# A decoder layer on one core: the order of work between the first and the second attention, batches 16 to 19

## The chip, the core and the metric

The kernel runs on one core of a Trainium2 chip. The core has a matrix engine (TensorE, PE in the profile), three engines for elementwise work (VectorE or DVE, ScalarE or ACT, GpSimd or POOL) and SyncE (SP), which here issues most of the DMAs. Each engine works through its own list of instructions in order, and they meet through semaphores only. The metric is the device time of one execution in microseconds (us).

## What is computed

One pre-norm decoder layer on 16 sequences of 64 tokens with 512 features, in float32:

```python
x = x + attn(layernorm(x))                    # 32 heads of 16, 8 key heads, causal, rotary
x = x + xattn(layernorm(x), ctx, pos, mask)   # 32 heads of 128, 8 key heads, rotary, masked by mask
x = x + ffn(layernorm(x))                     # rows quantized to int8, one 512x512 product
```

The second attention projects its keys and values from `ctx` and its queries from the normalized `x`. Its rotary tables are gathered by `pos`.

## The kernel before

The 1024 tokens are 8 rows of 128 tokens. A float32 product is made of three passes (`passes`, L435 to L437): each operand is split into a high part, rounded by ScalarE (`rounded`, L778), and the rest, subtracted by POOL (`rest_of`, L1087) or by DVE. Queries and keys of the second attention are split in three bfloat16 parts: high (ScalarE), remainder (POOL), middle (ScalarE), lowest (POOL).

The first attention goes through the 16 batches in a software pipeline. On every engine there is a loop `for n in range(B + ...)` with B = 16, unrolled when the program is built; its last iterations, 16 to 19, hold no new batch. They finish the first attention, normalize the rows for the second, and begin the second's first step (key head 0, batches 0 to 7): five projections (keys n = 0, queries n = 1 to 4), each with its rotation. Then comes `step2(0, 0, first=True)`, the rest of this first step, and a hardware loop over the other 15. The order within an iteration is written out by hand on each engine; dictionaries say in which iteration a row is treated:

```python
turns = {..., 17: NT + 4, 18: NT + 5}
norms = {..., 16: NT + 4, 17: NT + 5, 19: NT + 6}
stats = {..., 15: NT + 4, 16: NT + 5, 18: NT + 6}
first_projections = {B - 1: [0], B: [1], B + 1: [2, 3], B + 2: [4]}
```

NT is 8, and the index NT + r is the second normalization of row r, so 2 * NT - 2 is row 6 and 2 * NT - 1 row 7.

One row passes through these steps. The attention output o1 is split (ScalarE `ou_hi`; DVE `out_lo`, L1476), projected by PE (`project_out1`, L435 to L437, output `both`) and added to x by DVE (`add_out1`, L1492). DVE takes mean and variance (`statistics1`, L1354 to L1358), POOL raises the variance to the power -1/2 (`power`, L1103), DVE normalizes (`norm`, L1363), PE transposes (`norm_transpose`, L443), ScalarE copies the high part (`norm_hi`) and DVE subtracts the low part (`norm_lo`, L1372).

One projection (`project2`) passes through these: DVE multiplies by cosine and sine (`turn_first`, which calls `multiply`, L1454 to L1459); the two products are summed by POOL for n = 0 to 2 (`combine`, L1167) and by DVE for n = 3 and 4 (`combine`, L1470); then `high` (ScalarE), `remainder` (POOL), `middle` (ScalarE), `lowest` (POOL). `rot` has two buffers, `rest` three, so a rotation waits for the remainder of the projection two before it. The scores (`scores2`, L649) need the lowest part of all five; row 7's transposes stand on PE between their two halves.

Rows 5, 6 and 7 are normalized into `wo_raw`, the buffer for output weights, so SP loads its last quarter (L406) only when row 7 has been transposed. The split of these weights by ScalarE and POOL then stands ahead of POOL's first normalization of probabilities (`normalize2`, L1255), which PE transposes (L666). `cap_scores` (L1573, L1577) turns the mask, loaded by SP, into a cap for the scores.

Of the kernel before, what the change touches and what calls it, by code (L numbers as in the profile page):

```python
# [30 lines left out]
NT = TOK // P  # L31
# [67 lines left out]
def build(nc, x_in, ctxT_in, pos_in, mask_in, wq_in, wk_in, wv_in, wo_in, qw_in, ws_in, bias_in,  # L99
          const_in, rope_in, out):  # L100
    common, early, late = ExitStack(), ExitStack(), ExitStack()
    with common:
# [329 lines left out]
        def _(pe):  # L432
# [255 lines left out]
            def step2(i, hf, w, first=False):  # L688

                def projection(n):  # L690
                    if hf == 0:
                        pe.wait_ge(w_lo, count(5 * w + 7 + n))
                    project2(i, hf, n)

                if first:
                    pe.wait_ge(ln_lo, 2 * NT - 2)
                    norm_transpose(2 * NT - 2)
                    project_out1(NT - 1)
                else:
                    projection(0)  # L700
                    projection(1)
                    turn_probs2(i - 1, 0)
                    projection(2)
                    turn_probs2(i - 1, 1)
                    projection(3)
                    attend2(i - 1, 0)
                    attend2(i - 1, 1)
                    projection(4)
                    attend2(i - 1, 2)
                    attend2(i - 1, 3)  # L710
                    if hf == 1:
                        pe.wait_ge(wo_lo, count(2 * i + 6))
                    for t in range(NO):
                        project_out2(i - 1, t)
                scores2(i, first)
# [59 lines left out]
        def _(act):  # L775
# [127 lines left out]
            for n in range(B + LAG - 1):  # L903
# [36 lines left out]
                if n == 1:  # L940
                    context_hi(1)
                if n == B + 2:
                    middle(0, 0, 0)
                    high(a2, 0, 0, 1, k2, q2)
# [10 lines left out]
                if n == B + 1:  # L955
                    high(a2, 0, 0, 0, k2, q2)
                if n == B + 3:
                    middle(0, 0, 1)
                    high(a2, 0, 0, 2, k2, q2)
# [11 lines left out]
            def step2(i, hf, first=False, last=False):  # L971
# [9 lines left out]
                if first:  # L981
                    norm_hi(2 * NT - 2)
                else:
                    exponentials(i - 1)
# [17 lines left out]
                if not first:  # L1002
                    values_hi2(i, hf)
# [81 lines left out]
        def _(pool):  # L1085
# [119 lines left out]
            for n in range(B + LAG - 1):  # L1205
# [10 lines left out]
                if 0 <= n - 2 < B:  # L1216
                    if n < B:
                        pool.wait_ge(a1.prob, 2 * n)
                    else:
                        pool.wait_ge(w_lo, NPROJ + n - B + 3)  # L1220
                        pool.wait_ge(ln_rstd, stats[n - 1] + 1)
                    for r in fetches.get(n - 1, []):
                        pool.wait_ge(row_ld[r], 16)
                    value_blocks_lo(n - 2)
                if n == B + 1:
                    combine(0, 0, 0)
                if n == B + 2:
                    remainder(0, 0, 0)
                    combine(0, 0, 1)
                if n in stats:  # L1230
                    power(stats[n])
                if n == B + 2:
                    lowest(0, 0, 0)
                if n == B + 3:
                    remainder(0, 0, 1)
                    combine(0, 0, 2)
                    lowest(0, 0, 1)
                for r in fetches.get(n, []):
                    fetch_rows(r)
                for m in splits_lo.get(n, []):  # L1240
                    piece_rest(m, NPROJ - 1)
                if n == B - 2:
# [21 lines left out]
            def step2(i, hf, w, first=False, last=False):  # L1264
# [14 lines left out]
                remainder(i, hf, 2)  # L1279
# [4 lines left out]
                lowest(i, hf, 3)  # L1284
                remainder(i, hf, 4)
                lowest(i, hf, 4)
                if first:
                    power(2 * NT - 1)
# [50 lines left out]
        def _(dve):  # L1339
# [154 lines left out]
            for n in range(B + LAG - 1):  # L1494
# [57 lines left out]
                if n == B + 2:  # L1552
                    turn_first(2)
# [4 lines left out]
                if n in stats:  # L1558
# [74 lines left out]
            def step2(i, hf, first=False, last=False):  # L1633
# [17 lines left out]
                if first:  # L1651
                    norm_lo(2 * NT - 2)
                    dve.wait_ge(table, NT // 2)
                else:
# [18 lines left out]
                if first:  # L1673
                    add_out1(NT - 1)
                    statistics1(2 * NT - 1)

                    norm(2 * NT - 1)
                    cap_scores()
# [148 lines left out]
```

## Time and profile before

| | |
|---|---|
| three runs | 790.02, 793.06, 793.43 us, median 793.06 |
| profiled execution | 792.09 us, its span from first to last instruction 790.2 us |
| mean granted clock of TensorE | 0.959 of full |
| busy | PE 717.5 us (91%), DVE 585.2 (74%), POOL 545.0 (69%), ACT 364.6 (46%) |

The page's second part cuts the span into 40 slices of 19.8 us; a digit is the busy share in tenths:

```profile
PE   5679999999866899999999999999999999999583
DVE  5884554656856678778778787687787877878987
ACT  4586576657522434444353453452443444435232
POOL 3766636388554877787688687787777878777346
PEclk9879999999998899999999999999999999999795
```

The two slices with a 6 for PE behind the start, 217 to 257 us, hold iterations 17 to 19 and the first step of the second attention. In the timelines a row has start, duration, engine, line, output and inputs; in brackets stands how long the engine sat idle before it and what released it.

### The profile page before, as it was taken

What the parts mean: (1) busy time and instruction counts of PE and PEld (TensorE: products, weight loads), DVE (VectorE), ACT (ScalarE), POOL (GpSimd) and SP (SyncE); (2) the same over time, 40 slices, a digit from 0 to 9 for tenths busy, and PEclk for the clock granted to TensorE, in tenths of its full rate; (3) what the DMA queues carried; (4) which work ended last, traced back from release to release, by engine and by line L of the source; (5) the groups of instructions that cost most, each with busy time, mean ns of one, the idle gap of its engine ahead of it and who ended that gap; (6) DMA issues with size and microseconds to landing.
All of it is one profiled execution on the core that took longest, in us unless ns stands there. A gap on an engine that the chain in (4) does not pass through costs nothing.

```text
span 790.2 us, 14287 instructions
## 1 busy us (share of the span) xinstructions
PE 717.5 (91%) x5150; PEld 589.9 (75%) x5152; DVE 585.2 (74%) x912; ACT 364.6 (46%) x930; POOL 545.0 (69%) x497
## 2 busy tenths in 40 slices
PE   5679999999866899999999999999999999999583
PEld 4569899988755687777878877878778777787451
DVE  5884554656856678778778787687787877878987
ACT  4586576657522434444353453452443444435232
POOL 3766636388554877787688687787777878777346
PEclk9879999999998899999999999999999999999795
DMA  9201120013412211101201012012010110000002
GB/s 330 91 1 41 54 68 28 26 42 107 121 54 91 96 44 52 53 13 66 67 13 66 19 49 78 13 53 80 13 53 20 67 59 13 13 27 2 1 27 80
DMA packets 21969, 43.33 MB, mean 55 GB/s; under 512 B 2096, under 2 KB 10416, under 8 KB 19632
## 3 DMA queue, kind: packets, MB, share of 16 engines
q1 hardware_dynamic: 20496, 39.76, 15.0%
q0 software_dynamic: 1440, 3.15, 1.4%
q8 instruction: 18, 0.29, 0.2%
q14 instruction: 15, 0.12, 0.1%
HBM read 34.51 MB, written 6.29 MB: 52 GB/s over the span
## 4 chain that ended last, share of the span: by engine, by line
PE 63%; DVE 14%; POOL 10%; issue 8%; DMA 2%; ACT 2%; SPq 0%; POOLq 0%; DVEq 0%; ACTq 0%
PE bank L435 17%; PE bank L436 15%; PE bank L437 15%; PE both L682 4%; PE bank L649 3%; POOL wol_sb L1087 3%; PE bank L666 2%; POOL q2l_sb L1087 1%; PE both L435 1%; PE both L437 1%; PE both L436 1%; POOL rest_sb L1087 1%; PE bank L557 1%; POOL s_sb L1255 1%; DVE stat_sb L1354 1%
## 5 line engine op out<-in xcount | busy, mean ns | idle before, releaser
L435 PE MATMUL bank<-xTh_sb,wqh_sb 128*128 128x512 f32 (+1 forms) x320 | 126.3, 395 | 1.9 <-DVE rope_s_sb L1399 1.9
L436 PE MATMUL bank<-xTl_sb,wqh_sb 128*128 128x512 f32 (+1 forms) x320 | 121.8, 381 | 0.0
L437 PE MATMUL bank<-xTh_sb,wql_sb 128*128 128x512 f32 (+1 forms) x320 | 121.5, 380 | 0.0
L435 PE MATMUL bank<-woh_sb,o2h_sb 128*128 128x512 f32 x256 | 105.1, 411 | 2.1 <-DVE o2l_sb L1480 2.1
L436 PE MATMUL bank<-wol_sb,o2h_sb 128*128 128x512 f32 x256 | 102.3, 400 | 0.0
L437 PE MATMUL bank<-woh_sb,o2l_sb 128*128 128x512 f32 x256 | 102.3, 400 | 0.0
L1486 DVE TENSOR_TENSOR x_sb<-x_sb,bank 128x512 f32<-128x512 f32 x64 | 43.9, 687 | 47.3 <-PE bank L437 46.8
L435 PEld LDWEIGHTS bank<-xTh_sb,wqh_sb 128*128 128x128 f32 x320 | 62.3, 195 | 14.1 <-DVE rope_s_sb L1399 2.3
L437 PEld LDWEIGHTS bank<-xTh_sb,wql_sb 128*128 128x128 f32 x320 | 62.4, 195 | 11.8
L436 PEld LDWEIGHTS bank<-xTl_sb,wqh_sb 128*128 128x128 f32 x320 | 62.5, 195 | 9.7
L778 ACT ACTIVATE q2h_sb<-rot_sb 128x512 bf16<-128x512 f32 x64 | 40.3, 630 | 48.0 <-DVE rot_sb L1470 30.9
L435 PEld LDWEIGHTS bank<-woh_sb,o2h_sb 128*128 128x128 f32 x256 | 48.7, 190 | 17.5 <-DVE x_sb L1486 2.7
L1087 POOL TENSOR_TENSOR wol_sb<-wo_raw_sb,woh_sb 128x512 fp32r<-128x512 f32 x36 | 50.3, 1428 | 12.0 <-ACT woh_sb L778 12.0
L1454 DVE TENSOR_TENSOR rot_sb<-bank,cos_sb 128x512 f32<-128x512 f32 x80 | 54.7, 684 | 4.6 <-POOL rest_sb L1087 3.0
L437 PEld LDWEIGHTS bank<-woh_sb,o2l_sb 128*128 128x128 f32 x256 | 48.8, 191 | 11.8
L1103 POOL TENSOR_TENSOR rstd_sb<-rstd_sb,minus_half_sb 128x1 f32<-128x1 f32 x24 | 14.5, 607 | 61.5 <-DVE rstd_sb L1358 61.3
L436 PEld LDWEIGHTS bank<-wol_sb,o2h_sb 128*128 128x128 f32 x256 | 48.9, 191 | 10.5
L965 ACT ACTIVATE s_sb<-s_sb 128x512 f32<-128x512 f32 x32 | 20.1, 632 | 78.0 <-DVE s_sb L1591 78.0
L1480 DVE TENSOR_TENSOR o2l_sb<-both,o2h_sb 128x1024 fp32r<-128x1024 f32 x32 | 39.2, 1225 | 22.1 <-ACT o2h_sb L778 21.6
L1502 DVE TENSOR_REDUCE shift_sb<-bank 128x8 f32<-128x512 f32 x32 | 21.8, 682 | 42.1 <-PE bank L437 42.0
L649 PE MATMUL bank<-k2h_sb,q2h_sb 128*128 128x64 bf16 x256 | 45.8, 196 | 5.8 <-POOL q2l_sb L1087 5.1
L1087 POOL TENSOR_TENSOR rest_sb<-rot_sb,q2h_sb 128x512 f32<-128x512 f32 x32 | 37.4, 1170 | 19.4 <-ACT q2h_sb L778 19.4
(223 smaller groups left out, 2442.5 us busy)
## 6 DMA issues: line engine op xcount, KB each, us to landing
wq_raw_sb<-wq SPq DMA_DIRECT2D x9, 1024.0 KB, 4.8
wo_raw_sb<-wo SPq DMA_DIRECT2D x8, 1024.0 KB, 4.7
v_store<-stage_sb SPq DMA_DIRECT2D x32, 128.0 KB, 1.9
v_raw_sb<-v_store SPq DMA_DIRECT2D x16, 256.0 KB, 2.7
wk_raw_sb<-wk SPq DMA_DIRECT2D x9, 256.0 KB, 2.7
x_sb<-x SPq DMA_DIRECT2D x8, 256.0 KB, 7.3
ctx_raw_sb<-ctxT SPq DMA_DIRECT2D x2, 1024.0 KB, 11.8
wq_raw_sb<-wv SPq DMA_DIRECT2D x8, 256.0 KB, 6.1
```

What stands on the lines that cost most here:

```text
L435: nc.tensor.matmul(o, lhs[0], rhs[0], start=first, stop=False)
L436: nc.tensor.matmul(o, lhs[0], rhs[1], start=False, stop=False)
L437: return nc.tensor.matmul(o, lhs[1], rhs[0], start=False, stop=last)
L649: t = nc.tensor.matmul(o, q2[u][:, bb, 2 * hp:2 * hp + 2, :].rearrange("p j t -> p (j t)"), k2[v][:, bb * T:(bb + 1) * T], start=n == 0, s ...
L682: m = nc.tensor.matmul(OU[b][:, cols], v2[u][rows, t, :], pT2[c][v][rows, t % 2, :, :].rearrange("p a c -> p (a c)"), start=n == 0, stop=n ...
L778: return nc.scalar.activation(o, i, ACT.Copy)
L965: nc.scalar.activation(s, s, ACT.Exp, scale=SCALE2).then_inc(a2.exp, 1)
L1087: return nc.gpsimd.tensor_tensor(o, i, h, ALU.subtract)
L1454: tt(v(r), v(ps[:, :]), cos, ALU.mult).then_inc(a.rot_a, 1)
L1480: tt(by_batch(o2[c][1]), attended, f32(by_batch(o2[c][0])), ALU.subtract).then_inc(a2.ou_lo, 1)
L1486: tt(x[:, r, :], x[:, r, :], SC[t % 2][:, :], ALU.add).then_inc(a2.summed, 1)
L1502: nc.vector.tensor_reduce(shift[:, n % 2, c, :], sc[c], AX.X, ALU.max, negate=True).then_inc(a1.shifted, 1)
```

## The change

It reorders instructions on five lists; what each computes is the same.

- DVE: in iteration 18 the statistics of row 6 come ahead of the second query's rotation; in the first step `norm_lo` of row 6 and the wait for the table move behind row 7's statistics and `cap_scores`, and `norm` of row 7 behind them.
- POOL: the keys' sum moves from iteration 17 to 16, the sums of the first and second query from 18 and 19 to the ends of 17 and 18; remainders and lowest parts move with them, ahead of the powers of row 6. The power of row 7 moves from behind the last lowest part to ahead of the last remainder. Before batch 15's value blocks POOL waits for its keys' sum.
- ScalarE: `high` of the keys comes ahead of row 4's copy, `middle` of keys and first query one iteration sooner, behind the copies of rows 4 and 5; row 6's copy moves behind `high` of the third query.
- PE: the last output projection comes ahead of row 6's transposes.

```diff
--- before.py
+++ after.py
@@ -693,9 +693,9 @@
                     project2(i, hf, n)
 
                 if first:
+                    project_out1(NT - 1)
                     pe.wait_ge(ln_lo, 2 * NT - 2)
                     norm_transpose(2 * NT - 2)
-                    project_out1(NT - 1)
                 else:
                     projection(0)
                     projection(1)
@@ -939,8 +939,9 @@
                     keep_context_values(units_late[n])
                 if n == 1:
                     context_hi(1)
+                if n == B + 1:
+                    high(a2, 0, 0, 0, k2, q2)
                 if n == B + 2:
-                    middle(0, 0, 0)
                     high(a2, 0, 0, 1, k2, q2)
                 if n == B - 5:
                     act.wait_ge(a1.proj, NPAIR * NQ)
@@ -952,10 +953,9 @@
                     keep_rows(row_turns[n])
                 for m in splits_hi.get(n, []):
                     split_piece(m, 2)
-                if n == B + 1:
-                    high(a2, 0, 0, 0, k2, q2)
+                if n in (B + 1, B + 2):
+                    middle(0, 0, n - B - 1)
                 if n == B + 3:
-                    middle(0, 0, 1)
                     high(a2, 0, 0, 2, k2, q2)
 
             def exponentials(i):
@@ -978,9 +978,7 @@
                 def query(n):
                     high(a2, i, hf, n, k2, q2)
 
-                if first:
-                    norm_hi(2 * NT - 2)
-                else:
+                if not first:
                     exponentials(i - 1)
                 next_piece(0)
                 if not first:
@@ -999,7 +997,9 @@
                     out_hi2(i - 1, 1)
                 middle(i, hf, 2)
                 query(3)
-                if not first:
+                if first:
+                    norm_hi(2 * NT - 2)
+                else:
                     values_hi2(i, hf)
                 middle(i, hf, 3)
                 next_piece(3)
@@ -1219,26 +1219,29 @@
                     else:
                         pool.wait_ge(w_lo, NPROJ + n - B + 3)
                         pool.wait_ge(ln_rstd, stats[n - 1] + 1)
+                    if n == B + 1:
+                        pool.wait_ge(a2.rope, 1)
                     for r in fetches.get(n - 1, []):
                         pool.wait_ge(row_ld[r], 16)
                     value_blocks_lo(n - 2)
+                if n == B:
+                    combine(0, 0, 0)
                 if n == B + 1:
-                    combine(0, 0, 0)
+                    remainder(0, 0, 0)
                 if n == B + 2:
-                    remainder(0, 0, 0)
-                    combine(0, 0, 1)
+                    lowest(0, 0, 0)
+                    remainder(0, 0, 1)
+                if n == B + 3:
+                    lowest(0, 0, 1)
+                    remainder(0, 0, 2)
                 if n in stats:
                     power(stats[n])
-                if n == B + 2:
-                    lowest(0, 0, 0)
-                if n == B + 3:
-                    remainder(0, 0, 1)
-                    combine(0, 0, 2)
-                    lowest(0, 0, 1)
                 for r in fetches.get(n, []):
                     fetch_rows(r)
                 for m in splits_lo.get(n, []):
                     piece_rest(m, NPROJ - 1)
+                if n in (B + 1, B + 2):
+                    combine(0, 0, n - B)
                 if n == B - 2:
                     pool.wait_ge(a1.score, 2 * (B - QB))
                     pool.wait_ge(vg_mm, 4 * GP)
@@ -1276,16 +1279,17 @@
                     remainder(i, hf, 1)
                     combine(i, hf, 2)
                     lowest(i, hf, 1)
-                remainder(i, hf, 2)
+                    remainder(i, hf, 2)
                 lowest(i, hf, 2)
                 remainder(i, hf, 3)
                 if not first:
                     values_lo2(i, hf)
                 lowest(i, hf, 3)
+                if first:
+                    power(2 * NT - 1)
                 remainder(i, hf, 4)
                 lowest(i, hf, 4)
                 if first:
-                    power(2 * NT - 1)
                     values_lo2(i, hf)
                 for n in range(1, NROPE):
                     next_piece(n)
@@ -1550,12 +1554,13 @@
                 if n == B + 1:
                     turn_first(1)
                 if n == B + 2:
+                    statistics1(stats[n])
                     turn_first(2)
                 if n in norms:
                     norm(norms[n])
                 if n in turns and n >= B:
                     norm_lo(turns[n])
-                if n in stats:
+                if n in stats and n != B + 2:
                     statistics1(stats[n])
                 if n in turns and n < B:
                     norm_lo(turns[n])
@@ -1648,10 +1653,7 @@
                 if not first:
                     mask_and_shift(i - 1, 1 - hf)
                     sums(i - 1)
-                if first:
-                    norm_lo(2 * NT - 2)
-                    dve.wait_ge(table, NT // 2)
-                else:
+                if not first:
                     turn(0)
                     probs_lo(i - 1, 0)
                     turn(1)
@@ -1673,9 +1675,10 @@
                 if first:
                     add_out1(NT - 1)
                     statistics1(2 * NT - 1)
-
+                    dve.wait_ge(table, NT // 2)
+                    cap_scores()
+                    norm_lo(2 * NT - 2)
                     norm(2 * NT - 1)
-                    cap_scores()
                     norm_lo(2 * NT - 1)
 
                 if last:
```

## Rows read from the trace of the kernel before

**Rows 1.** Windows: us, busy (count) of PE, PEld, DVE, ACT, POOL; PEclk; DMA share; GB/s.

```profile
230.00:235.00 5.00, 0.90 (x4) 0.38 (x2) 1.91 (x6) 1.06 (x2) 4.46 (x5) 0.95 0.44 141
235.00:240.00 5.00, 1.38 (x6) 1.31 (x7) 4.80 (x7) 0.45 (x2) 1.75 (x2) 0.50 0.00 0
```

**Rows 2.** Timeline of PE, 215 to 263 us.

```profile
215.78 0.36 PE L435 MATMUL both<-pT1h_sb,vd_sb 128*128 128x256 f32 x1 [1.52 <-DVE o1l_sb L1476]
...
217.64 0.48 PE L435 MATMUL both<-woh_sb,o1h_sb 128*128 128x512 f32 x1
...
220.48 0.39 PE L435 MATMUL bank<-xTh_sb,wqh_sb 128*128 128x512 f32 x1
...
227.49 0.60 PE L443 MATMUL bank<-const_sb,wo_raw_sb 128*128 128x128 f32 x4
...
230.50 0.40 PE L437 MATMUL bank<-xTh_sb,wql_sb 128*128 128x512 f32 x1
238.62 1.09 PE L443 MATMUL bank<-const_sb,wo_raw_sb 128*128 128x128 f32 x4 [7.73 <-DVE wo_raw_sb L1363]
239.36 0.78 PE L435 MATMUL both<-woh_sb,o1h_sb 128*128 128x512 f32 x1
...
248.41 0.23 PE L649 MATMUL bank<-k2h_sb,q2h_sb 128*128 128x64 bf16 x1 [5.11 <-POOL q2l_sb L1087]
...
250.96 0.94 PE L443 MATMUL bank<-const_sb,wo_raw_sb 128*128 128x128 f32 x4
...
262.88 1.11 PE L666 MATMUL bank<-const_sb,s_sb 128*128 128x128 f32 x4 [3.41 <-POOL s_sb L1255]
```

**Rows 3.** Timeline of DVE, 213 to 246 us.

```profile
213.36 0.55 DVE L1363 TENSOR_SCALAR xn_sb<-x_sb,mv_sb,rstd_sb 128x512 f32<-128x512 f32 x1
...
218.90 1.65 DVE L1363 TENSOR_SCALAR wo_raw_sb<-x_sb,mv_sb,rstd_sb 128x512 f32<-128x512 f32 x1
...
223.47 0.69 DVE L1454 TENSOR_TENSOR rot_sb<-bank,cos_sb 128x512 f32<-128x512 f32 x1 [1.60 <-PE bank L437]
...
228.76 0.69 DVE L1372 TENSOR_TENSOR xTl_sb<-bank,xTh_sb 128x512 fp32r<-128x512 f32 x1 [3.16 <-ACT xTh_sb L778]
...
230.30 0.15 DVE L1358 TENSOR_SCALAR rstd_sb<-mv_sb 128x1 f32<-128x1 f32 x1
233.42 0.69 DVE L1454 TENSOR_TENSOR rot_sb<-bank,cos_sb 128x512 f32<-128x512 f32 x1 [2.96 <-POOL rest_sb L1087]
...
235.65 1.65 DVE L1470 TENSOR_TENSOR rot_sb<-rot_sb,rope_s_sb 128x512 f32<-128x512 f32 x1
237.33 0.69 DVE L1476 TENSOR_TENSOR o1l_sb<-both,o1h_sb 128x512 fp32r<-128x512 f32 x1
...
243.40 0.69 DVE L1492 TENSOR_TENSOR x_sb<-x_sb,both 128x512 f32<-128x512 f32 x1 [1.37 <-PE both L437]
...
245.07 0.15 DVE L1358 TENSOR_SCALAR rstd_sb<-mv_sb 128x1 f32<-128x1 f32 x1
```

**Rows 4.** Timeline of POOL, 230 to 262 us.

```profile
230.54 0.55 POOL L1103 TENSOR_TENSOR rstd_sb<-rstd_sb,minus_half_sb 128x1 f32<-128x1 f32 x1 [7.70 <-DVE rstd_sb L1358]
...
232.16 1.15 POOL L1087 TENSOR_TENSOR rest_sb<-rot_sb,q2h_sb 128x512 f32<-128x512 f32 x1
...
240.94 1.40 POOL L1087 TENSOR_TENSOR q2l_sb<-xn_sb,q2m_sb 128x512 bf16<-128x512 f32 x1 [4.19 <-ACT q2m_sb L778]
...
247.20 1.15 POOL L1087 TENSOR_TENSOR q2l_sb<-rest_sb,q2m_sb 128x512 bf16<-128x512 f32 x1 [0.74 <-ACT q2m_sb L778]
...
256.37 5.46 POOL L1087 TENSOR_TENSOR wol_sb<-wo_raw_sb,woh_sb 128x512 fp32r<-128x512 f32 x4 [1.96 <-ACT woh_sb L778]
```

**Rows 5.** Timeline of ACT, 228 to 247 us.

```profile
228.13 0.60 ACT L778 ACTIVATE xTh_sb<-bank 128x512 fp32r<-128x512 f32 x1 [4.63 <-PE bank L443]
...
246.49 0.63 ACT L778 ACTIVATE q2m_sb<-rest_sb 128x512 bf16<-128x512 f32 x1 [1.85 <-POOL rest_sb L1087]
```

**Rows 6.** Chain that ended last, in order of time: start, us, what.

```profile
251.93 3.65 DMA wo_raw_sb<-wo
```

## The prediction

> **What bounds the kernel now.** I read the page's 40 slices first: TensorE is 90% busy or more nearly everywhere after the start, except in slices 11 and 12 (217 to 257 us), where the digit is 6. This is the passage from the first attention to the second, batches 16 to 19 of the loop and the first step behind it, and all of the change lies in it. The windows show it: PE is busy 0.90 and 1.38 us of two times 5 us, the vector engines are partly busy [rows 1]. PE's timeline shows what it waits for: 7.73 us ahead of row 6's transposes at 238.62, 5.11 us ahead of the first scores at 248.41, 3.41 us ahead of the first turned probabilities at 262.88 [rows 2]. Only these gaps can give something; from 217.64 to 230.90 PE runs without a gap.
>
> Followed back, the first two gaps have one cause. The fourth rotation on DVE (the third query's; the keys' is the first) starts at 233.42, after 2.96 us of waiting for a remainder of POOL [rows 3]. POOL had itself stood 7.70 us, from 222.84 to 230.54, at the power of row 6's variance [rows 4], which DVE delivers at 230.45 (the row at 230.30). DVE delivers so late because it does row 5's low part first, and that starts at 228.76 after 3.16 us of waiting for ScalarE's copy at 228.13 [rows 3, 5], which follows PE's transposes at 227.49, behind three projections' worth of matmuls. So the keys' and first queries' splitting, which needs nothing of row 6, stands on POOL behind a power that stands behind PE.
>
> **The change, part by part.** No instruction is added or removed, DMAs included; five orders change. Times are of the profiled execution (792.09 us, span 790.2).
>
> *Statistics of row 6 ahead of turn 2 (DVE).* DVE idles 1.60 us before the second query's rotation at 223.47 [rows 3]. The statistics take 1.13 us (addition and statistics together run from 243.40 to 245.22, 1.82, less 0.69 for the addition). They end near 223.0 instead of 230.45. They fit the gap, so their cost is 0; without that gap it would be 1.13. What is late next on DVE is row 5's low part, unmoved at 228.76, since the matmuls ahead of it don't move. The 1.08 us behind it goes: the fourth rotation can start at 229.4.
>
> *POOL: keys' sum in batch 16, remainders and sums one batch sooner, power behind them.* The keys' sum is ready at about 213.4, in a time in which POOL otherwise waits for row 5's variance, so it costs 0. POOL had done the second sum by 222.84 [rows 4]; the same work in another order ends there again. Then come the keys' lowest part and the first query's remainder, 1.15 each (row at 232.16), by 225.2, and the power (0.55) by 225.8. The third sum waits for the rotation that ends near 225.6, and is done by 227.1. So the fourth rotation finds its buffers free at 229.4, 4.0 us sooner than 233.42.
>
> *ScalarE.* The first query's middle part now stands behind row 5's copy at 228.13. Behind this copy follow that middle part, the high part of o1 and the second query's high part, 0.6 us each or a little less [rows 5]: 230.4. POOL's second remainder then ends at 231.6. The new wait costs the fourth rotation nothing. The sum behind it is ready at 231.6 too (rotation to sum 2.23, 233.42 to 235.65).
>
> *DVE's fourth sum, o1's low part.* The sum took 1.65 last time, of which 0.69 is its own size (other 128x512 rows) and the rest waiting behind POOL. I take 0.7, since POOL's remainder ends as it starts. Low part from 232.4 to 233.1 (0.69, row at 237.33), against 238.02 before.
>
> *PE: last output projection ahead of row 6's transposes.* It starts at 233.2. At the full clock the same projection took 2.84 us (217.64 to 220.48), after the long gap 3.9 (from 239.36 until DVE, released by it, adds at 243.40) [rows 2, 3]. The gap ahead of it is now 2.3 us instead of 7.7; I take 2.84, since a gap of 1.52 us (before 215.78) left the projection behind it at 2.84 and the clock from 230 to 235 is still 0.95 [rows 1, 2], and keep 3.9 for the range. It ends at 236.1, the transposes (0.60, row at 227.49) at 236.7. Before, they came first and the projection hid behind the rotations; now it delays them by 2.84, in time that was idle.
>
> *The tail to the first scores.* Row 6's high copy on ScalarE stands ahead of the third query's middle part: copy to 237.3 (0.60), middle to 237.9 (0.63), POOL's lowest part to 239.1 (1.15). Here the power of row 7 now stands ahead of the last remainder. DVE: row 6's norm waits for POOL's lowest part of the second query (from 231.6 by 0.74 and 1.15 to 233.5) and ends at 234.1 (0.55); fifth rotation and sum end at 236.9 (2.23 and 0.7); addition and statistics 1.82, to 238.7. POOL takes the power at 239.1 without a wait, to 239.7. It costs its own 0.55, and whatever DVE is later than 239.0; queued behind it are the last remainder, lowest part and with them the scores. Remainder to 240.8 (1.15), ScalarE's answer 0.74, lowest part 1.15 [rows 4]: scores at 242.7 against 248.41: 5.7 us sooner.
>
> *Bounds.* If DVE loses the next POOL instruction as well at row 6's norm, 1.15 later, the power waits 0.9. If the projection and transposes run at the lower clock level, 1.06 and 0.3 more. Both together: 3.4 us sooner. On the other side, nothing before 227.49 can move up, so 6 is the most. I take 5.2, near the upper end, as the rows are followed link by link and only half of one mishap is charged.
>
> *From the scores on.* Half the scores, row 7's transposes at 250.96 [rows 2], the last quarter of the output weights (3.65 us, [rows 6]), its split and then POOL's four low parts (5.46, [rows 4]) lead in series to 262.88. All hang on the scores' start. The mask's conversion, row 6's low part and row 7's norm, which DVE does later than before relative to this, begin at 238.7 and last under 4 us, before the transposes at about 245.2. So the 5.2 us arrive whole. PE restarts at the lower level after 235 and again in these later gaps as before [rows 1]; that differs by a microsecond between executions.
>
> Sum: 792.09 - 5.2 = 786.9. The median of the runs, 793.06, is 1.0 above the profiled run, so I say 787.2.
>
> *A row that speaks against it.* The norm of a row took 0.55 us at 213.36 (row 4) with POOL idle, 1.65 at 218.90 (row 5) beside POOL's work [rows 3]; and POOL's lowest part took 1.40 at 240.94 beside DVE's sum, against 1.15 [rows 4]. One blocks the other. The change puts the keys' sum on POOL at the very start of the norm at 213.36. DVE follows its own instruction at once there, while POOL needed 0.09 after DVE's result (230.45 to 230.54), so DVE should be first, and POOL pays 0.5 in idle time. The Trainium skill (SBUF — State Buffer, "Who interferes with whom") says that whichever of the two issues first has the shared port pair for the whole instruction and the other blocks fully; the rows agree, and by it the gain depends on who is first. With POOL first the outcome is the first rival.
>
> **Rivals.**
> *The port goes to POOL.* The keys' sum holds off the norm at 213.36 by its 1.3 us, and PE, which waits until 215.78 for DVE's low part of o1 [rows 2], is late by as much until 230.9; row 6's norm loses 0.9. For: 218.90 took 1.65. Against: the order at 213.36. Gain 5.2 - 2.2 = 3.0: 789.2.
> *The gain isn't handed on.* The low part of o1 is no earlier than 238.02, or the end at 262.88 hangs on another transfer. For: the 3.41 us gap hangs on weights, not on scores. Against: their last quarter is requested only behind row 7's transposes [rows 2, 6]. If o1's low part stays: projection at 238.2, then 9.5 us to the scores: 247.7, gain 0.7, or none at the lower clock. 792.3.
> *Slower: the clock.* PE's work from 233 on comes in short pieces, and the granted clock, 1.00 before, was 0.50 after the 7.73 us gap [rows 1]. If it stays at that level from 233.2 until the loop runs steadily: projection and transposes +2.6, two projections ahead of 262.88 +4.6 and half the scores +1.2, less the 3.4 us gap that covers them: 5.0, which eats the gain. From there each microsecond of work at the lower level costs 0.5; with 5 to 6 us more of it, +2.8: 795. It decides when the level doesn't rise within the scores. Against: after 238.62 it rose during the projection (3.9 us, and not twice 2.84).
>
> **Numbers.** Forecast 0.64 (its own range 785 to 789); port 0.18; not handed on 0.09; clock 0.09. Runs before lie between 790.02 and 793.43, so 1.7 either way is added at both ends: 784.0 to 791.2. Half a per cent is 4 us, about what a measurement of this kernel can tell from no change: faster is below 789.1. Forecast 0.62 faster and 0.02 same; port 0.08 and 0.10; not handed on 0.08 same and 0.01 slower; clock 0.03 same and 0.06 slower. Faster 0.70, same 0.23, slower 0.07.
>
> **What would show it.** Row 6's variance near 223; POOL's 7.7 us stall gone, with a stall of some 3 us near 226 instead, ended by PE's transposes over ScalarE; fourth rotation at 229.4; the last output projection at 233.2, ahead of row 6's transposes; scores near 242.7; the gaps behind them unchanged in length. I am wrong if DVE is later before 217, if POOL waits at row 7's power, or if scores move and 262.88 doesn't.

## The result and the profile after

The changed kernel takes 786.08 us (median of 15 runs, 782.26 to 789.50). The kernel before, run 12 times more beside it, has a median of 790.64 us now instead of 793.06. The ratio is 0.9943, 95% interval 0.9929 to 0.9957: 4.6 us faster. The profiled execution took 786.66 us, its span is 784.9 (790.2 before). A second set of runs of the same kernel gave 0.9922 (0.9895 to 0.9948).

Executions differ before the change can act: PE's first wait for DVE's low part of o1, at 215.78 in the kernel before [rows 2], is at 214.30 here, and between 214.0 and 216.8 in the others below. So times within the passage are compared as distances from this wait, the mark. What lies behind the first turned probabilities is the same code in all kernels.

The page's slices of the kernel after, PE and its clock:

```profile
PE   5669999999886899999999999999999999999583
...
PEclk9999999999998899999999999999999999999795
```

One of the two slices with a 6 is now an 8. The timeline of PE after, the answer to [rows 2]: the mark, the last output projection, row 6's transposes, the first score, the first turned probabilities.

```profile
214.30 0.36 PE L435 MATMUL both<-pT1h_sb,vd_sb 128*128 128x256 f32 x1 [1.51 <-DVE o1l_sb L1480]
...
231.57 0.51 PE L435 MATMUL both<-woh_sb,o1h_sb 128*128 128x512 f32 x1 [2.16 <-DVE o1l_sb L1480]
...
235.91 0.73 PE L443 MATMUL bank<-const_sb,wo_raw_sb 128*128 128x128 f32 x4
...
242.79 0.24 PE L649 MATMUL bank<-k2h_sb,q2h_sb 128*128 128x64 bf16 x1 [6.16 <-POOL q2l_sb L1087]
...
257.89 1.11 PE L666 MATMUL bank<-const_sb,s_sb 128*128 128x128 f32 x4 [3.97 <-POOL s_sb L1258]
```

From the mark to the scores it is 28.49 us, against 32.63 before: 4.14 sooner. To the first turned probabilities it is 43.59 against 47.10: 3.51. The projection now stands ahead of the transposes, after 2.16 us of idling instead of 7.73, and takes 4.34 us.

The timeline of DVE after, the answer to [rows 3] (norm of row 4, statistics of row 6, fourth rotation, norm of row 6, statistics of row 7, the first pair of the mask's conversion):

```profile
211.88 0.55 DVE L1367 TENSOR_SCALAR xn_sb<-x_sb,mv_sb,rstd_sb 128x512 f32<-128x512 f32 x1
...
221.17 0.15 DVE L1362 TENSOR_SCALAR rstd_sb<-mv_sb 128x1 f32<-128x1 f32 x1
...
227.88 0.68 DVE L1458 TENSOR_TENSOR rot_sb<-bank,cos_sb 128x512 f32<-128x512 f32 x1
...
231.43 0.86 DVE L1367 TENSOR_SCALAR wo_raw_sb<-x_sb,mv_sb,rstd_sb 128x512 f32<-128x512 f32 x1
...
237.81 0.15 DVE L1362 TENSOR_SCALAR rstd_sb<-mv_sb 128x1 f32<-128x1 f32 x1
237.92 1.71 DVE L1578 TENSOR_SCALAR cap_sb<-s_sb 128x512 bf16<-128x512 int32 x2
```

Row 6's variance is done at 221.32 instead of 230.45, the fourth rotation starts at 227.88 instead of 233.42. In the timeline of POOL after, the answer to [rows 4] (keys' sum, power of row 6, third sum, first query's lowest part), the wait of 7.70 us ahead of the power is gone, and two shorter ones stand elsewhere:

```profile
212.02 1.54 POOL L1167 TENSOR_TENSOR rot_sb<-rot_sb,rope_s_sb 128x512 f32<-128x512 f32 x1 [2.38 <-DVE rope_s_sb L1463]
...
222.26 0.54 POOL L1103 TENSOR_TENSOR rstd_sb<-rstd_sb,minus_half_sb 128x1 f32<-128x1 f32 x1
224.26 1.29 POOL L1167 TENSOR_TENSOR rot_sb<-rot_sb,xn_sb 128x512 f32<-128x512 f32 x1 [1.46 <-DVE xn_sb L1463]
227.83 1.16 POOL L1087 TENSOR_TENSOR q2l_sb<-rest_sb,q2m_sb 128x512 bf16<-128x512 f32 x1 [2.29 <-ACT q2m_sb L778]
```

The chain that ended last, of the kernel after, from row 6's transposes to the weight load (start, us, what; the two middle parts on ScalarE and the second lowest part on POOL, 0.53, 0.64 and 1.16 us long, are left out):

```profile
236.11 0.54 PE bank L443 x4
...
236.67 0.60 ACT xTh_sb L778
...
237.86 1.15 POOL q2l_sb L1087
239.01 0.86 POOL rstd_sb L1103
239.87 0.98 POOL rest_sb L1087
...
242.79 2.74 PE bank L649 x48
245.54 0.92 PE bank L443 x4
...
246.47 4.58 DMA wo_raw_sb<-wo
```

It shows the tail in series, as the prediction laid it out: transposes, ScalarE's copy of row 6, middle part, lowest part, row 7's power, remainder, middle, lowest, scores, row 7's transposes, load. The windows of the kernel after (us, busy of PE, PEld, DVE, ACT, POOL, granted clock, DMA share, GB/s), the answer to [rows 1]:

```profile
230.00:232.00 2.00, 0.43 (x2) 0.38 (x3) 1.87 (x3) 1.26 (x2) 1.26 (x3) 1.00 0.72 207
232.00:234.00 2.00, 2.00 (x8) 1.56 (x7) 1.94 (x4) 0.00 (x0) 1.32 (x2) 0.69 0.00 0
234.00:236.00 2.00, 2.00 (x6) 1.41 (x6) 1.02 (x2) 0.00 (x0) 0.00 (x0) 0.50 0.00 0
```

The granted clock is at its upper level, 2.4 GHz, while PE idles and starts the projection, and is at the lower, 1.2 GHz, for the rest of it.

### The profile page after: what moved, and what is told of

It is laid out like the page before. It is cut to its first block, busy times and chain, and to the rows that moved or that the text cites. A ratio compares the mean times of both kernels' runs of the same rounds, so it can differ in the third digit from the quotient of the medians.

```text
span 784.9 us, 14287 instructions
## 1 busy us (share of the span) xinstructions
PE 714.5 (91%) x5150; PEld 585.9 (75%) x5152; DVE 587.3 (75%) x912; ACT 364.7 (46%) x930; POOL 544.8 (69%) x497
## 3 DMA queue, kind: packets, MB, share of 16 engines
q0 software_dynamic: 1440, 3.15, 1.3%
## 4 chain that ended last, share of the span: by engine, by line
PE 62%; DVE 17%; POOL 8%; issue 7%; ACT 3%; DMA 2%; SPq 0%; POOLq 0%; DVEq 0%; ACTq 0%
PE bank L435 16%; PE bank L437 15%; PE bank L436 15%; PE bank L649 4%; PE both L682 3%; POOL wol_sb L1087 2%; PE bank L666 2%; PE both L435 2%; PE both L437 2%; PE both L436 2%; DVE rot_sb L1474 1%; POOL rest_sb L1087 1%; PE bank L557 1%; POOL q2l_sb L1087 1%; DVE stat_sb L1358 1%
## 5 line engine op out<-in xcount | busy, mean ns | idle before, releaser
L436 PE MATMUL bank<-xTl_sb,wqh_sb 128*128 128x512 f32 (+1 forms) x320 | 120.1, 375 | 0.0
L437 PEld LDWEIGHTS bank<-xTh_sb,wql_sb 128*128 128x128 f32 x320 | 60.8, 190 | 11.8
```

Source lines behind the costliest of these rows:

```text
L436: nc.tensor.matmul(o, lhs[0], rhs[1], start=False, stop=False)
L437: return nc.tensor.matmul(o, lhs[1], rhs[0], start=False, stop=last)
```

## The experiments

My theory was that the stall of POOL at row 6's power is what the change removes, and that one edit, the statistics, does that. The rival was that the new orders on PE, POOL and ScalarE carry the gain. Ratios are to runs of the kernel before on the same chip.

**The statistics alone**, on the kernel before:

```diff
                 if n == B + 2:
+                    statistics1(stats[n])
                     turn_first(2)
...
-                if n in stats:
+                if n in stats and n != B + 2:
                     statistics1(stats[n])
```

> The kernel before with one edit: row 6's statistics ahead of the second query's rotation on DVE; the other four orders stay. Theory (the stall of POOL at row 6's power is the whole gain): POOL's 7.7 us wait goes, the first scores start 4 to 5 us sooner than in the kernel before, ratio to before 0.993 to 0.996, as good as the whole change. Rival (the new orders on PE, POOL and ScalarE carry the gain): under 2 us sooner, ratio 0.998 to 1.000.

Measured: 0.9920 (0.9906 to 0.9933), 785.02 us. POOL's row of row 6's power in this kernel:

```profile
222.11 0.55 POOL L1103 TENSOR_TENSOR rstd_sb<-rstd_sb,minus_half_sb 128x1 f32<-128x1 f32 x1 [0.25 <-DVE rstd_sb L1358]
```

PE's timeline of this kernel: mark, first score, first turned probabilities.

```profile
214.81 0.36 PE L435 MATMUL both<-pT1h_sb,vd_sb 128*128 128x256 f32 x1 [1.51 <-DVE o1l_sb L1476]
...
242.53 0.24 PE L649 MATMUL bank<-k2h_sb,q2h_sb 128*128 128x64 bf16 x1 [4.57 <-POOL q2l_sb L1087]
...
257.32 0.73 PE L666 MATMUL bank<-const_sb,s_sb 128*128 128x128 f32 x4 [3.42 <-POOL s_sb L1255]
```

POOL waits 0.25 us instead of 7.70. The scores stand 27.72 us behind the mark, 4.91 sooner than before, the turned probabilities 42.51, 4.59 sooner, although the projection ran partly at the lower clock level here too (0.62 from 235 to 238 us). One of five edits gives as much as all five: its ratio is lower than that of the first set of the changed kernel, with intervals that just overlap, and can't be told from the second's, 0.9922. The theory holds, and the rival's under 2 us is excluded. The ratio is better than both theories had it.

**The statistics back**, on the changed kernel:

```diff
                 if n == B + 2:
-                    statistics1(stats[n])
                     turn_first(2)
...
-                if n in stats and n != B + 2:
+                if n in stats:
                     statistics1(stats[n])
```

> The changed kernel with row 6's statistics back behind row 5's low part on DVE, all other edits kept. Theory: POOL waits again for the power of row 6, now with only the second query's sum behind it, so some of the gain goes: scores 2 to 3 us later than in the changed kernel, ratio to before 0.996 to 0.999. Rival (the new orders carry it): as the changed kernel, 0.994.

Measured: 0.9963 (0.9942 to 0.9985). POOL's power of row 6 in this kernel:

```profile
230.29 0.55 POOL L1103 TENSOR_TENSOR rstd_sb<-rstd_sb,minus_half_sb 128x1 f32<-128x1 f32 x1 [6.79 <-DVE rstd_sb L1362]
```

POOL waits 6.79 us at the same instruction again. The scores come 30.05 us behind the mark, 1.6 later than in the changed kernel, whose projection took as long (4.34 us, 4.31 here), and 2.6 sooner than before. In the new order the keys' lowest part and the first query's remainder stand ahead of the wait and no longer behind it; how the 2.6 us divide among the four remaining edits was not tried. The ratio lies in the theory's range, its 2 to 3 us were a little too many.

**Row 6's transposes first again**, on the changed kernel:

```diff
-                    project_out1(NT - 1)
                     pe.wait_ge(ln_lo, 2 * NT - 2)
                     norm_transpose(2 * NT - 2)
+                    project_out1(NT - 1)
```

> The changed kernel with PE's last two steps in the old order, row 6's transposes ahead of the last output projection. Theory (the projection now delays row 6's copy, but row 7's power on POOL waits for the projection anyway): ScalarE's copy of row 6 some 3 us sooner, POOL then waits about 4 us at row 7's power instead of at the lowest part; scores within 1 us of the changed kernel, ratio 0.994 to 0.996. Rival (the projection ahead of the transposes costs its 4 us): scores 3 to 4 us sooner, ratio 0.989 to 0.991.

Measured: 0.9956 (0.9941 to 0.9971). POOL's power of row 7:

```profile
241.76 0.88 POOL L1103 TENSOR_TENSOR rstd_sb<-rstd_sb,minus_half_sb 128x1 f32<-128x1 f32 x1 [3.89 <-DVE rstd_sb L1362]
```

The copy of row 6 is early, and POOL waits 3.89 us at the power of row 7 instead, which hangs on the projection by way of DVE's addition and statistics. Scores 28.83 us behind the mark, 0.34 later than in the changed kernel. So in this arrangement two paths lead from the projection to the scores, and undoing one leaves the other.

**Row 7's power back** behind the last lowest part, on the changed kernel:

```diff
-                if first:
-                    power(2 * NT - 1)
                 remainder(i, hf, 4)
                 lowest(i, hf, 4)
                 if first:
+                    power(2 * NT - 1)
                     values_lo2(i, hf)
```

> The changed kernel with row 7's power on POOL back behind the last lowest part. Theory: its own 0.7 us leave the path to the scores, ratio 0.993 to 0.994. Rival (row 7's norm and transposes then come late, behind the first half of the scores): no gain or up to 1 us lost, 0.994 to 0.996.

Measured: 0.9917 (0.9901 to 0.9933). Its profiled execution had the projection at the upper clock level (2.86 us), so the pair to compare it with is the second profile of the changed kernel, below: 26.35 us to the scores against 26.90. The 0.55 us are the 0.70 by which the power held up POOL there, less 0.16 by which the remainder behind it takes longer here (1.33 us instead of 1.17). The rival's delay didn't come: row 7's transposes begin as the first half of the scores ends. The ratio is better than both ranges, but can't be told from the second set of the changed kernel.

**The changed kernel again**, for the spread of its profile:

> The changed kernel itself, next to the others on one chip. 0.993 to 0.996 again; its profile shows whether the last output projection takes 4.3 us or 2.8 and whether the weight load behind row 7's transposes takes 4.6 us, as in its first profile, or 2.7 to 3.9, as in the others.

Measured: 0.9922 (0.9895 to 0.9948). PE's timeline:

```profile
214.04 0.36 PE L435 MATMUL both<-pT1h_sb,vd_sb 128*128 128x256 f32 x1 [1.52 <-DVE o1l_sb L1480]
...
231.32 0.50 PE L435 MATMUL both<-woh_sb,o1h_sb 128*128 128x512 f32 x1 [2.16 <-DVE o1l_sb L1480]
...
234.18 0.60 PE L443 MATMUL bank<-const_sb,wo_raw_sb 128*128 128x128 f32 x4
...
240.94 0.24 PE L649 MATMUL bank<-k2h_sb,q2h_sb 128*128 128x64 bf16 x1 [6.16 <-POOL q2l_sb L1087]
...
255.32 1.11 PE L666 MATMUL bank<-const_sb,s_sb 128*128 128x128 f32 x4 [3.66 <-POOL s_sb L1258]
```

Same kernel, same idling of 2.16 us ahead of the projection, but the projection takes 2.86 us and not 4.34 (the granted clock is 1.00 from 230 to 236 us), and the scores stand 26.90 us behind the mark, 5.73 sooner than before. The turned probabilities follow at 41.28, 5.82 sooner. So the clock within the projection differs between executions of one program, and with it 1.6 us of the gain.

**Eight extra matmuls of 128x512** in PE's idle time ahead of the projection, their result unused:

```diff
+                    for f in range(8):
+                        nc.tensor.matmul(TR[1][:, :], w_pieces[0][1][:, 0, :], xT[0][:, 0, half(0)], start=True, stop=True)
                     project_out1(NT - 1)
```

> The changed kernel with 8 extra 128x512 matmuls (1.9 us at the full clock) on PE in its idle time ahead of the last output projection; their result is used by nothing. Theory (the projection took 4.3 us instead of 2.8 because the granted clock fell during it after 2.2 us of idling): the projection takes 2.8 to 2.9 us in the profile, scores 1.5 us sooner, ratio to before 0.991 to 0.9935. Rival (the clock falls within the projection whatever stands ahead, or its level there differs between executions and is not set by this gap): no gain, 0.994.

Measured: 0.9889 (0.9870 to 0.9908). PE's timeline behind the extra matmuls (projection, transposes):

```profile
231.79 0.50 PE L435 MATMUL both<-woh_sb,o1h_sb 128*128 128x512 f32 x1 [0.30 <-DVE o1l_sb L1482]
...
234.65 0.60 PE L443 MATMUL bank<-const_sb,wo_raw_sb 128*128 128x128 f32 x4
```

The projection takes 2.86 us, and the scores stand at 26.90 again, 1.59 sooner than in the first profile of the changed kernel. As the unaided kernel also has executions with 2.86, this one profile doesn't show that the extra matmuls hold the clock; all three profiles with them had 2.86, while of the six without any extra matmuls, where the projection stands first, four had 4 us or more. The ratio gained more than the theory's range. The chain of this kernel shows a second difference, the load behind row 7's transposes:

```profile
245.09 2.69 DMA wo_raw_sb<-wo
```

It takes 2.69 us, against 4.58 and 3.8 in the two profiles of the changed kernel and 3.65 before [rows 6]. I come back to it.

**The statistics, and the projection ahead of the transposes**, on the kernel before:

```diff
+                    project_out1(NT - 1)
                     pe.wait_ge(ln_lo, 2 * NT - 2)
                     norm_transpose(2 * NT - 2)
-                    project_out1(NT - 1)
```

(with the diff of the statistics alone)

> The kernel before with two edits: row 6's statistics ahead of the second query's rotation, and on PE the last output projection ahead of row 6's transposes; ScalarE's copy of row 6 stays ahead of the second query's middle part. Theory (the projection ahead of the transposes is a cost, which the moved copy only partly hides): the copy and with it all of ScalarE's and POOL's parts come 3 to 4 us later than with the statistics alone; ratio to before 0.995 to 0.998. Rival (the projection stands in idle time and costs nothing): as the statistics alone, 0.992.

Measured: 0.9974 (0.9957 to 0.9992). ScalarE's copy of row 6 in this kernel, and PE's mark and first score:

```profile
239.15 0.60 ACT L778 ACTIVATE xTh_sb<-bank 128x512 fp32r<-128x512 f32 x1 [8.26 <-PE bank L443]
```

```profile
216.43 0.36 PE L435 MATMUL both<-pT1h_sb,vd_sb 128*128 128x256 f32 x1 [1.51 <-DVE o1l_sb L1476]
...
247.56 0.23 PE L649 MATMUL bank<-k2h_sb,q2h_sb 128*128 128x64 bf16 x1 [8.44 <-POOL q2l_sb L1087]
```

The scores stand 31.13 us behind the mark, 3.41 later than with the statistics alone. ScalarE waits 8.26 us for the copy, against 4.37 with the statistics alone, while the second query's middle part stands behind it. The new order on PE is a cost of some 3 us by itself. In the changed kernel, where the copy stands later, it costs nothing: the run with the transposes first had its scores 0.34 us later. The copy's place alone was not varied.

**The late copy**, three edits on the changed kernel: row 7's power back as above, ScalarE's copy of row 6 one place later still, and DVE's work on rows 6 and 7 ahead of the mask's conversion:

```diff
-                if first:
-                    norm_hi(2 * NT - 2)
-                else:
+                if not first:
                     values_hi2(i, hf)
                 middle(i, hf, 3)
                 next_piece(3)
                 query(4)
+                if first:
+                    norm_hi(2 * NT - 2)
...
-                    cap_scores()
                     norm_lo(2 * NT - 2)
                     norm(2 * NT - 1)
+                    cap_scores()
                     norm_lo(2 * NT - 1)
```

> The changed kernel with three edits: row 7's power on POOL behind the last lowest part, ScalarE's copy of row 6 behind the fourth query's high part, and on DVE row 6's low part and row 7's norm ahead of the mask's conversion. Theory (in the changed kernel the scores hang in series on the last output projection, over row 6's copy and row 7's power): scores 3 us sooner than in the changed kernel, and the end as much sooner: ratio to before 0.989 to 0.992. Rival (the end hangs on row 7's transposes and the weight load, which need the projection anyway): scores sooner, but the first turned probabilities not; ratio 0.992 to 0.995.

Measured: 0.9900 (0.9880 to 0.9921), 783.60 us. PE's timeline (mark, first score, first turned probabilities):

```profile
216.14 0.36 PE L435 MATMUL both<-pT1h_sb,vd_sb 128*128 128x256 f32 x1 [1.49 <-DVE o1l_sb L1479]
...
241.44 0.20 PE L649 MATMUL bank<-k2h_sb,q2h_sb 128*128 128x64 bf16 x1 [2.98 <-POOL q2l_sb L1087]
...
255.93 1.12 PE L666 MATMUL bank<-const_sb,s_sb 128*128 128x128 f32 x4 [3.40 <-POOL s_sb L1258]
```

The scores stand 25.30 us behind the mark, 3.19 sooner than in the first profile of the changed kernel and 1.60 sooner than in the second, although the second half of the projection ran at the lower level. The turned probabilities, at 39.79, move with them, so the rival falls. The three edits were not tried apart; the run above shows 0.55 us for the power's. **With ten more extra matmuls behind the transposes:**

```diff
                     norm_transpose(2 * NT - 2)
+                    for f in range(10):
+                        nc.tensor.matmul(TR[1][:, :], w_pieces[0][1][:, 0, :], xT[0][:, 0, half(0)], start=True, stop=True)
```

(and the eight ahead of the projection)

> The kernel with the three edits of the late copy, the 8 extra matmuls ahead of the last output projection, and 10 more behind row 6's transposes; their results are used by nothing. Theory: the first half of the scores and row 7's transposes run at the full clock, 1.5 to 2 us less on the path, ratio 0.986 to 0.990. Rival (the extra matmuls end behind the last lowest part and push the scores, or the clock has fallen by then all the same): no better than the late copy alone, 0.990 to 0.993.

Measured: 0.9881 (0.9854 to 0.9908). Scores at 25.36 us, as without them. PE idled 2.27 us behind the last extra matmul, still at a granted clock of 1.00; in the two microseconds from 242 on it was 0.55 and 0.50, and the first half of the scores took 2.56 us, as in the kernel before (2.55). The theory's mechanism failed, and that the ratio lies in its range is not its doing; the load took 2.67 us. **With only the eight ahead of the projection:**

> The kernel with the late copy of row 6 (three edits on the changed kernel) and only the 8 extra matmuls ahead of the last output projection. Theory (with the late copy the projection no longer stands on the path, so its clock doesn't matter): as the late copy alone, 0.988 to 0.991. Rival (the clock of the projection still counts, over row 7's statistics): 1.5 us sooner, 0.986 to 0.988.

Measured: 0.9872 (0.9849 to 0.9895), 781.33 us. Scores at 25.36, as with the late copy alone (25.30), so the projection's clock is off the path, as the theory says; but the ratio lies in the rival's range. The load took 2.5 us instead of 3.7, and the turned probabilities stand at 38.84 instead of 39.79. These 0.95 us are less than half of the 2.2 by which the two ratios differ; the rest is not accounted for, and the two intervals overlap.

**Eight small matmuls instead**, to separate the load from the clock, on the changed kernel and on the late copy:

```diff
+                    for f in range(8):
+                        nc.tensor.matmul(TR[1][:, 0:T], ident16[:, :], causal16[:, :], start=True, stop=True)
                     project_out1(NT - 1)
```

> The changed kernel with 8 extra bfloat16 matmuls of 128x64 (some 0.25 us in all) where the 8 of 128x512 stood; their result is used by nothing. The three kernels with the large extra matmuls took 2.5 to 2.7 us for the weight load behind row 7's transposes, the nine profiles without 3.5 to 4.6. Theory (what shortens the load is the length of PE's list, not the activity): load 2.5 to 2.8 us, ratio to before 0.990 to 0.993. Rival (activity ahead): load 3.5 to 4.6, ratio as the changed kernel, 0.992 to 0.995.

Measured: 0.9897 (0.9877 to 0.9917). PE's timeline (mark, projection, transposes, first score, turned probabilities):

```profile
214.85 0.36 PE L435 MATMUL both<-pT1h_sb,vd_sb 128*128 128x256 f32 x1 [1.53 <-DVE o1l_sb L1482]
...
232.14 0.74 PE L435 MATMUL both<-woh_sb,o1h_sb 128*128 128x512 f32 x1 [1.92 <-DVE o1l_sb L1482]
...
236.59 0.60 PE L443 MATMUL bank<-const_sb,wo_raw_sb 128*128 128x128 f32 x4
...
243.36 0.23 PE L649 MATMUL bank<-k2h_sb,q2h_sb 128*128 128x64 bf16 x1 [6.17 <-POOL q2l_sb L1089]
...
256.92 0.66 PE L666 MATMUL bank<-const_sb,s_sb 128*128 128x128 f32 x4 [1.77 <-POOL s_sb L1260]
```

The projection is slow (4.45 us), the scores stand at 28.51 as in the first profile of the changed kernel, yet the load, issued at 247.03, takes 2.6 us (ScalarE's split of the weights, released by it, starts at 249.68), and the turned probabilities stand at 42.07 instead of 43.59. The theory had the load right; the ratio is just better than its range.

> The late copy (three edits on the changed kernel) with the same 8 small matmuls. Theory (length of the list): load 2.5 to 2.8 us, first turned probabilities as early as with the 8 large ones, ratio 0.986 to 0.989. Rival (activity): load 3.5 to 4.6, ratio as the late copy alone, 0.989 to 0.991.

Measured: 0.9880 (0.9863 to 0.9897), 781.21 us; load 2.8 us, scores 25.32, turned probabilities 39.03, as the theory has it. This kernel and the late copy with the eight large matmuls have lower medians than both kernels that were compared, though their intervals just touch that of the second set of the changed kernel, 0.9895 to 0.9948; between the two the runs don't decide.

## Why the forecast came out as it did

*The cause of the stall, and its removal.* Held. The statistics end 0.2 us from where they were put (221.32, with the mark 1.48 earlier than before, against 223.0), the fourth rotation and the projection start within 0.2 us of theirs (227.88 for 229.4; 231.57 for 233.2). The statistics alone give the whole gain. The stall forecast near 226 came in two pieces, 1.46 and 2.29 us, the second ended by ScalarE. One link was early and cost nothing: with the keys' sum gone from there, POOL's second sum doesn't end at 222.84 again, and the power of row 6 ends 1.5 us ahead of the 225.8 of the working.

*The projection at 2.84 us.* This term was mis-sized in one execution and right in the other: 4.34 us in the first profile, 2.86 in the second. I had taken the small value from the clock of 0.95 in [rows 1], a mean over 5 us of one execution, and 3.9 as the upper end (by the rows named there, 239.36 to 243.40, it is 4.04); 4.34 lies above both. A single trace can't show a term that differs between executions.

*"It delays them ... in time that was idle."* Wrong as a reading of that edit by itself: the new order on PE costs 3.4 us where the copy keeps its place. With all five edits it is near nothing, since the other path, over row 7's power, takes as long.

*The tail.* The links were right, one price wasn't: row 7's power took 0.90 us instead of 0.55, in both profiles. DVE's mask conversion runs beside it there; in the kernel before and in the four runs above where it runs beside none (statistics alone, statistics with the projection, power back, late copy), it took 0.55. The conversion took 3.15 us (1.71 and 1.44 for two pairs) where it took 1.24 in the kernel before (0.75 and 0.49). Its own delay cost nothing, because row 7's transposes stand behind the first half of the scores anyway.

*The gain arrives whole.* Held by the second profile (5.73 at the scores, 5.82 at the probabilities); in the first 0.6 of 4.14 was lost: the load took 4.58 us instead of 3.65, while POOL's four low parts took 5.00 instead of 5.46, which makes 0.47 of it.

*The sum.* 5.2 us were taken; the scores moved by 4.14 and 5.73 in the two profiles, and the median by 4.6. That the first profile has its scores at 242.79, where 242.7 was forecast, is luck: its mark is 1.48 early, and the projection took 1.5 too long. In the second they stand at 242.68 when the mark is put back by its 1.74, and there the links add up as forecast. 787.2 was too high by 1.1, and errors of opposite sign stand behind it: the profiled execution it starts from lay 1.45 above the later median, and 0.3 was added to 786.9 without a working, while the gain was 0.64 smaller than 5.2. The range, too, doesn't follow from its own terms: 1.7 on either side of 785 to 789 is 783.3 to 790.7, not 784.0 to 791.2.

*The rivals.* The port went to DVE, as forecast: the norm at 211.88 took 0.55 us, and POOL's keys' sum beside it 1.54 instead of 1.3. The clock rival named the right place, the projection, at a price of 1.5 us instead of 7.8. The gain that isn't handed on had the projection at 238.2; it started at 231.57.

## What to carry to other kernels

Where an engine stands long at one wait, ask first whether the waiting instruction needs to be ahead of those queued behind it, or whether what it waits for could be made earlier in a gap of its producer; that one move brought the scores 4.9 us forward, the four reorderings around it 2.6 without it. An order that looks free because the engine idles there is free only if no other engine's in-order list stands behind its result. And a saving of half a per cent is to be read from distances within the traces of two or more executions: one execution of the same program differed from the next by 1.6 us within this passage.

## What the runs showed that was not expected

The granted clock fell from 2.4 to 1.2 GHz during a projection that followed only 2.16 us of idling, in one profile of the changed kernel and not in another. In all, the projection took 4 us or more in six of the eight profiles in which it stands ahead of row 6's transposes without the large extra matmuls, and 2.86 us in the three with them.

The load of 256 KB behind row 7's transposes took 3.5 to 4.6 us in the nine profiles of kernels without extra matmuls and 2.5 to 2.8 us in the five with eight or more of them, large or small, whether the clock had fallen or not. So it isn't PE's activity; it may be the length of PE's list ahead of it, or what is fetched for it at that moment.

The traces bear on the second. Each of the fourteen has, near this load, one packet of the kind "instruction" on queue q8, 16 KB that take 0.9 to 1.4 us. In the nine with the long load it starts 0.8 to 2.1 us after the load does. In four of the other five it starts 0.1 to 0.8 us ahead of the load, and in the fifth 0.3 us after it, with the longest load of the five (2.79 us). The two in which it starts latest, 1.7 and 2.1 us after, have the longest loads of all, 4.28 and 4.58. Its line in the view of the DMA queues (packets, MB, share of the engines), for the changed kernel from 246 to 250 us, with the load issued at 246.47:

```profile
q8 instruction: 1, 0.02, 1.5%
```

In the kernel with the eight large matmuls, with the load issued at 245.09, the view from 242 to 246 us has this packet (share 1.8%) and no other.

So the extra matmuls may shorten the load by moving this packet ahead of it. That is an agreement of fourteen profiles, not shown as the cause: no run moves the packet and leaves the rest.
